# The last feed-forward network of a twelve-stage decoder: unrolled with two batches in flight, its weights and most tokens quantised during the attention before it

**Profiler page.** One profiled execution on the slowest core, in us unless ns is written; L12 is line 12 of the kernel. 1 busy time (PEld: TensorE's weight loads), 2 busy tenths in 40 slices (PEclk: granted clock), 3 DMA queues, 4 the chain that ended last, 5 costly groups with the idle time before them and its releaser, 6 DMA issues.

```text
span 2163.1 us, 34918 instructions
## 1 busy us (share of the span) xinstructions
PE 1633.6 (76%) x12474; PEld 1166.9 (54%) x12482; DVE 1440.8 (67%) x3279; ACT 1108.6 (51%) x2268; POOL 744.6 (34%) x895
## 2 busy tenths in 40 slices
PE   6588842539998888757778799989999978888422
PEld 5244431428876555536666667655579845555211
DVE  3576650257776996558988767859944574788586
ACT  4588820127665675157566345537744421566332
POOL 2345425368885022387887202220000100021100
PEclk9799855869999999857877899999999989999655
DMA  2200011100000000100000100000000000000000
GB/s 84 94 11 11 6 51 40 40 23 1 1 2 1 1 2 2 37 0 1 1 1 1 54 2 2 2 11 2 2 1 1 16 1 1 16 2 1 1 0 20
DMA packets 10278, 29.26 MB, mean 14 GB/s; under 512 B 2097, under 2 KB 6647, under 8 KB 9089
## 3 DMA queue, kind: packets, MB, share of 16 engines
q1 hardware_dynamic: 8066, 24.98, 3.2%
q0 software_dynamic: 2048, 2.12, 0.3%
HBM read 23.92 MB, written 5.24 MB: 13 GB/s over the span
## 4 chain that ended last, share of the span: by engine, by line
PE 39%; DVE 16%; issue 15%; POOL 14%; ACT 2%; DMA 0%; POOLq 0%; DVEq 0%; ACTq 0%
PE PS L1105 5%; PE PS L1187 4%; DVE negmax L2302 3%; PE PS L1247 3%; POOL big L733 3%; PE PS L1443 3%; PE PS L1454 3%; POOL big L721 2%; DVE V L2766 2%; POOL big L729 2%; PE PS L1579 2%; PE PS L1269 2%; PE PS L1679 1%; PE PS L1162 1%; PE PS L1261 1%
## 5 line engine op out<-in xcount | busy, mean ns | idle before, releaser
L1861 ACT ACTIVATE big<-PS 128x1024 f32<-128x1024 f32 (+1 forms) x256 | 248.3, 971 | 138.4 <-PE PS L1198 138.2
L2302 DVE TENSOR_REDUCE negmax<-PS 128x4 f32<-128x1024 f32 x192 | 234.6, 1222 | 43.8 <-PE PS L1187 42.6
L626 POOL TENSOR_TENSOR rstd<-veps,mhalf 128x2 f32<-128x2 f32 x80 | 57.3, 717 | 513.5 <-DVE veps L2181 512.9
L1187 PE MATMUL PS<-KS,QS 32*128 32x256 f32 (+1 forms) x1152 | 133.1, 317 | 46.9 <-DVE negmax L2302 40.5
L1187 PEld LDWEIGHTS PS<-KS,QS 32*128 32x128 f32 x1152 | 85.2, 186 | 122.0 <-DVE negmax L2302 91.7
L1198 PE MATMUL PS<-QS,KS 32*128 32x256 f32 (+1 forms) x1152 | 134.0, 320 | 1.0 <-ACT big L1861 1.0
L1247 PE MATMUL PS<-big,V 128*32 128x256 f32 (+1 forms) x2048 | 134.1, 380 | 0.0
L651 POOL TENSOR_TENSOR res<-resb,XB 128x256 f32<-128x256 f32 x24 | 17.4, 726 | 298.4 <-ACT resb L1931 298.4
L1917 ACT ACTIVATE KS<-PS,NB,W 128x256 fp32r<-128x256 f32 x160 | 81.6, 561 | 71.4 <-PE PS L1105 45.4
L2055 ACT ACTIVATE QT<-x_tok,rt 128x128 f32<-128x128 f32 x256 | 78.1, 387 | 74.2 <-PE PS L1568 74.2
L1579 PE MATMUL PS<-OT,SEL 16*128 16x256 f32 x256 | 79.4, 459 | 46.4 <-DVE V L2770 46.4
(11 more groups left out here) (414 smaller groups left out, 4648.7 us busy)
## 6 DMA issues: line engine op xcount, KB each, us to landing
W<-in_wpack SPq DMA_DIRECT2D x1, 4180.0 KB, 12.3
W<-in_wpack SPq DMA_DIRECT2D x1, 2836.5 KB, 9.3
W<-in_wpack SPq DMA_DIRECT2D x1, 2560.0 KB, 8.3
W<-in_wpack SPq DMA_DIRECT2D x3, 772.0 KB, 4.2
mask_i<-in_mask SPq DMA_DIRECT2D x8, 256.0 KB, 2.7
W<-in_wpack SPq DMA_DIRECT2D x1, 1798.0 KB, 6.9
x_tok<-in_x SPq DMA_DIRECT2D x1, 1024.0 KB, 4.9
ctxT<-in_ctx SPq DMA_DIRECT2D x1, 1024.0 KB, 7.4
```

Of the source, the lines that this page charges most:

```text
L1187: mm = nc.tensor.matmul(PS[:, MAXB[half], o], QS[r, bm % 2, tm, j * P:(j + 1) * P], KS[r, bm % 2, tm, k], start=not a.causal, stop=last)
L1861: nc.scalar.activation(PX[:, T % 2, 2 * p:2 * p + 2, 0:cols], PS[:, exp_banks(g)[0]:exp_banks(g)[0] + 2, 0:cols], ACT.Exp, scale=a.scale). ...
L2302: ins = nc.vector.tensor_reduce(negmax[:, h:h + 2, :].rearrange("p h j -> p (h j)"), banks.rearrange("p h (j k) -> p (h j) k", j=2), AX.X, ...
```

**Timings so far.**

- median of 3 runs: 2178.47 us (2162.87 to 2180.34)
- the profiled execution, its time / its span: 2164.77 us / 2163.1 us
- busy share of the span: TensorE 76%, VectorE 67%, ScalarE 51%, GpSimd 34%
- instructions: 34918
- mean granted TensorE clock: 0.866

**Task.**

```python
def _L3_ffn_ref(x, w_gate, w_up, w_down):          # hidden 128, inner 512
    def _weight_quant(w):
        scale = 1.0 / jnp.clip(jnp.mean(jnp.abs(w)), 1e-05)
        return jnp.clip(jnp.round(w * scale), -1.0, 1.0) / scale
    def _act_quant(x):
        scale = 127.0 / jnp.clip(jnp.max(jnp.abs(x), axis=-1, keepdims=True), 1e-05)
        return jnp.clip(jnp.round(x * scale), -128.0, 127.0) / scale
    def _bitlinear(x, w):
        return jnp.einsum('bsi,oi->bso', _act_quant(x), _weight_quant(w))
    gate = jax.nn.silu(_bitlinear(x, w_gate))
    up = _bitlinear(x, w_up)
    return _bitlinear(gate * up, w_down)
...
x = _layernorm(x + _L3_xattn_ref(x, ctx_1024, ctx_1024, mask_Bx1x1xS2_ff1, ...))
x = _layernorm(x + _L3_ffn_ref(x, L3_ffn_w_gate, L3_ffn_w_up, L3_ffn_w_down))
```

**Change tried.** L3f loses its loops and is written out over the eight batches: the wide multiplication of batch b is issued ahead of the turning and the narrow multiplication of batch b-1, and gated values, quantised rows, scales and residuals have two places. The hidden rows are quantised with one maximum for both tiles; the subtraction of the rounding constant moves to GpSimd, which also normalises all batches but the last, and the clamp at -128 is gone. The weights' means are taken at the start of L3x (steps -1 to 1), and their rounding and the quantisation of tiles 0 to 5 and 6 to 11 stand in steps 64 to 70 of L3x; tiles 12 to 15 follow inside L3f. Some `stream_on` calls of L3x are dropped, and the result is stored in two pieces. The new parts (what they replace in L3f is printed above):

```diff
+            sp.wait_ge(x_done, last_x - 2)
+            sp.dma_start(out[:, 0:12, :], x_tok[:, 0:12, :]).then_inc(out_sent, 16)
             sp.wait_ge(x_done, last_x)
-            sp.dma_start(out, x_tok[:, :, :]).then_inc(out_sent, 16)
-            sp.wait_ge(out_sent, 16)
+            sp.dma_start(out[:, 12:16, :], x_tok[:, 12:16, :]).then_inc(out_sent, 16)
+            sp.wait_ge(out_sent, 32)
 ...
+            def L3f():
+                n = "L3f"
+                def subtract(b):
+                    for j in range(2):
+                        pool.wait_ge(sem(f"{n}_gq"), 2 * b + j + 1)
+                        if b >= 2:
+                            pool.wait_ge(sem(f"{n}_mT_psum"), b - 1)
+                        nc.gpsimd.tensor_scalar(h_quantised(b, j), h_of(KT, b, j), MAGIC, 127.0, ALU.subtract, ALU.min)\
+                          .then_inc(sem(f"{n}_hq"), 1)
+                def normalise(b):
+                    inverse_root(n, b)
+                    pool.wait_ge(sem("rstd"), before(n, "rstd") + b + 1)
+                    for j in range(2):
+                        ins = nc.gpsimd.tensor_scalar(x_tok[:, 2 * b + j, :], (res, resb)[b % 2][:, j, :], mv[:, j, 0:1],
+                                                      rstd[:, j:j + 1], ALU.subtract, ALU.mult)
+                    ins.then_inc(x_done, 1)
+                for b in range(B):
+                    subtract(b)
+                    if b:
+                        normalise(b - 1)
+                inverse_root(n, B - 1)
 ...
                         if g < 0:
                             stream_on(MAXB[0], 4 * (g % 2))
+                        elif n == "L3x" and g == 0:
+                            pe.wait_ge(sem("L3f_wsum"), 1)
+                            nc.tensor.matmul(PS[:, OUTB, 0:3], onesf[:, :], rts[:, 4, 0:3], start=True, stop=True)\
+                              .then_inc(sem("L3f_wmean_psum"), 1)
                         elif g < PAIRS:
-                            stream_on(OUTB, 4)
+                            if n == "L3x":
+                                pe.wait_ge(sem("L3f_wmean"), 1)
+                            if n != "L3x" or g >= 3:
+                                stream_on(OUTB, 4)
                         elif g >= PAIRS * B:
                             stream_on(XB_BANK, 3)
-                if not a.clip:
+                if not a.clip and n != "L3x":
                     stream_on(XB_BANK, 10)
 ...
             def L3f():
                 n = "L3f"
                 idb = identb[:, :]
+                def turn(b):
+                    pe.wait_ge(sem(f"{n}_nq"), n_ready(b))
+                    if b:
+                        pe.wait_ge(sem(f"{n}_nT"), b)
+                    for j in range(2):
+                        mm = nc.tensor.transpose(PS[:, 6, :].bitcast(BF16)[:, j * P:(j + 1) * P],
+                                                 n_tok[:, (2 * b + j) * P:(2 * b + j + 1) * P], idb)
                     mm.then_inc(sem(f"{n}_nT_psum"), 1)
+                def widen(b):
+                    pe.wait_ge(sem(f"{n}_nT"), b + 1)
+                    for j in range(2):
+                        if b:
+                            pe.wait_ge(sem(f"{n}_up"), 2 * (b - 1) + j + 1)
                         for k in range(2):
+                            mm = nc.tensor.matmul(PS[:, 2 * j + k, :], n_turned(b)[:, j * P:(j + 1) * P], tern[:, k, :],
                                                   start=True, stop=True)
+                        mm.then_inc(sem(f"{n}_h_psum"), 1)
+                def turn_h(b):
+                    for j in range(2):
+                        pe.wait_ge(sem(f"{n}_hq"), 2 * b + j + 1)
                         for c in range(4):
                             mm = nc.tensor.transpose(PS[:, 4 + j, :].bitcast(BF16)[:, c * P:(c + 1) * P],
+                                                     h_quantised(b, j)[:, c * P:(c + 1) * P], idb)
                     mm.then_inc(sem(f"{n}_mT_psum"), 1)
+                def narrow(b):
+                    pe.wait_ge(sem(f"{n}_mT"), b + 1)
+                    if b:
+                        pe.wait_ge(sem("var"), before(n, "var") + b)
                     for j in range(2):
                         for c in range(4):
+                            mm = nc.tensor.matmul(PS[:, 7, j * P:(j + 1) * P],
+                                                  h_turned[:, (4 * j + c) * P:(4 * j + c + 1) * P],
                                                   tern[:, 2, c * P:(c + 1) * P], start=c == 0, stop=c == 3)
                     mm.then_inc(sem("y"), 1)
+                turn(0)
+                pe.wait_ge(sem(f"{n}_tern"), 1)
+                for b in range(B):
+                    widen(b)
+                    if b + 1 < B:
+                        turn(b + 1)
+                    if b:
+                        turn_h(b - 1)
+                        narrow(b - 1)
+                turn_h(B - 1)
+                narrow(B - 1)
 ...
+                def copy_n(b):
+                    act.wait_ge(sem(f"{n}_nT_psum"), b + 1)
+                    nc.scalar.copy(n_turned(b)[:, 0:S], PS[:, 6, :].bitcast(BF16)[:, 0:S]).then_inc(sem(f"{n}_nT"), 1)
+                def silu(b):
+                    for j in range(2):
+                        act.wait_ge(sem(f"{n}_h_psum"), 2 * b + j + 1)
+                        if b >= 2:
+                            act.wait_ge(sem(f"{n}_gq"), 2 * (b - 2) + j + 1)
+                        nc.scalar.activation(h_of(QT, b, j), PS[:, 2 * j, :], ACT.Silu,
+                                             scale=rts[:, 2, 2 * b + j:2 * b + j + 1]).then_inc(sem(f"{n}_silu"), 1)
+                def copy_h(b):
+                    act.wait_ge(sem(f"{n}_mT_psum"), b + 1)
+                    for j in range(2):
+                        ins = nc.scalar.copy(h_turned[:, 512 * j:512 * (j + 1)], PS[:, 4 + j, :].bitcast(BF16)[:, 0:512])
                     ins.then_inc(sem(f"{n}_mT"), 1)
+                copy_n(0)
+                for b in range(B):
+                    silu(b)
+                    if b + 1 < B:
+                        copy_n(b + 1)
+                    if b:
+                        copy_h(b - 1)
+                copy_h(B - 1)
 ...
+                        if n == "L3x":
+                            if g == -1:
+                                L3f_weight_sums()
+                            elif g == 1:
+                                L3f_weight_means()
+                            elif g == PAIRS * B:
+                                L3f_ternary(0)
+                                L3f_ternary(1)
+                            elif g == PAIRS * B + 2:
+                                L3f_ternary(2)
+                                L3f_quantise(0, 6)
+                            elif g == PAIRS * B + 6:
+                                L3f_quantise(6, 12)
 ...
+            def L3f_weight_sums():
+                dve.wait_ge(*loaded("L3f"))
+                for k, name in enumerate(("wg", "wu", "wd")):
+                    ins = nc.vector.tensor_reduce(rts[:, 4, k:k + 1], w(f"L3f_{name}"), AX.X, ALU.add, apply_absolute_value=True)
+                    if k < 2:
+                        line.did(ins)
+                line.wait()
+                ins.then_inc(sem("L3f_wsum"), 1)
+            def L3f_weight_means():
+                dve.wait_ge(sem("L3f_wmean_psum"), 1)
+                nc.vector.tensor_scalar(weight_mean, PS[:, OUTB, 0:3], 1.0 / (512 * 128), 1e-5, ALU.mult, ALU.max)\
+                  .then_inc(sem("L3f_wmean"), 1)
+                dve.wait_ge(sem("L3f_wmean"), 1)
+                line.step(nc.vector.reciprocal(weight_scale, weight_mean))
+            def L3f_ternary(k):
+                tmp = big[:, 6144:6656]
+                line.step(nc.vector.tensor_scalar(tmp, w(f"L3f_{('wg', 'wu', 'wd')[k]}"), weight_scale[:, k:k + 1], 1.0, ALU.mult, ALU.min))
+                line.step(nc.vector.tensor_scalar(tmp, tmp, -1.0, MAGIC, ALU.max, ALU.add))
+                ins = nc.vector.tensor_scalar(tern[:, k, :], tmp, MAGIC, None, ALU.subtract)
+                if k < 2:
+                    line.step(ins)
+                else:
+                    ins.then_inc(sem("L3f_tern"), 1)
+                    dve.wait_ge(sem("L3f_tern"), 1)
+            def L3f_quantise(first, last):
+                dve.wait_ge(x_done, base["L3f"] - B + last // 2)
+                x = x_tok[:, first:last, :]
+                part, inv = rts[:, 0, first:last], rts[:, 1, first:last]
+                tmp = big[:, 6144 + first * P:6144 + last * P]
+                line.step(nc.vector.tensor_reduce(part, x, AX.X, ALU.max, apply_absolute_value=True))
+                line.step(nc.vector.tensor_scalar(part, part, 1e-5, 1.0 / 127, ALU.max, ALU.mult))
+                line.step(nc.vector.reciprocal(inv, part))
+                for k in range(2):
+                    line.did(nc.vector.tensor_scalar(rts[:, 2 + k, first:last], part, weight_mean[:, k:k + 1], None, ALU.mult))
```

(112 more changed lines are left out.)

54 lines of the change are left out of this document (1 added, 53 removed).

**After the run.** Faster: a run takes 3.3% less time than it did.

The changed kernel takes 2104.47 us (median of 4 runs, 2095.38 to 2110.96) against 2179.40 us (median of 4, 2162.87 to 2180.43) of the kernel before on the same chip: 0.967 of the time, 95% interval 0.9605 to 0.9735, so 72 us less (58 to 86). The prediction, 2098 us in a range of 2080 to 2118, holds it. The profiled execution took 2110.96 us, span 2109.2 us.

A forecast was written before the change was run, and what follows sets the result against it. The last network was taken as one unsaturated chain through four engines, VectorE longest; moved work and periods of 6.3 instead of 14.9 us bring the store 75 us earlier: 2103 from the median, 2088 from the fastest, taken as 2098, range 2080 to 2118.

The forecast's parts named there:

- VectorE should bind at 6.3 us, the other engines carry 4 to 5 us each: Last network's loop: VectorE sets the period, 6.3 us per batch with hand-overs; each other engine has 4 to 5 us.
- 5.8 us of VectorE work: Last network, per batch: what remains of VectorE's 12.4 us (99.0 / 8) after passes, tokens' quantisation, normalising and merged steps go.
- The loop from one wide multiplication to the second next: Last network: this dependency loop was put at 10.5 us for two batches, so it would not bind.
- GpSimd, now in every batch's chain, is slowed by VectorE beside it: Last network, strongest opposite case: 16 us batches, no overlap, 13 us moved lengthen attention; about 2195 us; slower by over 1%: 0.02.
- The tail: End of the last network: near 6 us to the store, after seven periods of 6.3 us.
- Some 3 us still delay the attention: Of about 13 us moved into the attention, some 3 lengthen it: weight sums at its start, second token group before last outputs.
- The moved work: Ahead of the first gated product: 14.3 us, nearly all VectorE work; about 13 move into the attention's drain, about 6 stay.
- The sum: First gated product at about 2025, then 6 us, seven periods of 6.3, tail near 6: store near 2083, 75 us earlier.

The follow-up runs named there:

- run 2097: No follow-up run: 2097 us is the time the traces' 66 us give from the lowest run of the kernel before, 2162.87 us; measured was 2095.4.

**Why the prediction was right, and which steps missed.**

**The outcome** (2104.5 us where 2098 was forecast, in a range of 2080 to 2118) came by the mechanism forecast: a chain of four engines, one batch at a time, became two overlapping ones, and work was taken out of the network. The network, from the end of the attention to the last store, went from 132.6 to 60.1 us. With the overlap alone undone it took 100.7 us, so 40.6 us of the 72.5 are the overlap of two batches: this is the main cause of the result. With everything that was moved into the attention put back into the network it took 75.7 us, so 15.6 are the move. The rest, 72.5 - 40.6 - 15.6 = 16.3 us, is what is left for the shorter loop, 2.4 us per batch (14.94 to 12.56 us with one batch in flight): the quantisation of the tokens is no longer between hidden rows and residual, and the turning of the next tokens is done ahead. This last share is a difference, no run isolates it, and the other two were each measured with the rest of the change in place; taken in another order the shares would differ.

**"VectorE should bind at 6.3 us, the other engines carry 4 to 5 us each."** This step missed, and that the number came out near (the gated products came every 6.5 us) is luck. GpSimd bound, without idle time, at 6.8 us per batch. Beside some 0.8 us for the inverse root and 1.7 for normalising, the 4 to 5 us forecast leave about 2 for the two passes that subtract the rounding constant, and these take 1.94 us each. Two runs show it. With one of the two passes on VectorE, a batch took a steady 6.39 us and GpSimd waited 1.22 us in each. With the pass written as addition and multiplication it took 698 ns and a batch 5.66 us, now bound by VectorE, which waited for no other engine in six batches; 5.8 us of VectorE work had been counted. (The 99.0 us that this count starts from hold some rounding ahead of the loop: 72.5 us in six batches make 12.1 us per batch, not 12.4.) The loop from one wide multiplication to the second next, forecast at 10.5 us for two batches, did not bind either: at VectorE's pace two batches took 11.3 us in that run. A warning stood in the kernel before, in whose groups of instructions on GpSimd these three stand (count | busy us, mean ns | idle us before):

```profile
L676 POOL TENSOR_SCALAR cap<-mask_i 128x512 f32<-128x512 int32 x8 | 15.5, 1936 | 15.5 <-DMA mask_i<-in_mask 14.9
L679 POOL TENSOR_SCALAR cap<-cap 128x512 f32<-128x512 f32 x8 | 4.9, 617 | 0.7
L687 POOL TENSOR_SCALAR KT<-QT 128x1024 f32<-128x1024 f32 x64 | 66.6, 1040 | 90.5 <-DVE QT L2321 71.1 <-ACT big L1883 18.3
```

The first is a comparison and a multiplication, the second an addition and a multiplication over the same 512 columns, the third a minimum and a maximum over 1024. Looking at the first two one takes the integer input for the cause; but with fp32 on both sides the subtraction still took 1949 ns, and with the change from fp32 to bf16 kept, addition and multiplication took 698 ns. So it is what the pass computes (its operations with their constants), and not its type. Which of subtraction and minimum is the slow one no run separates; the third row shows that a minimum need not be. The Trainium skill (GPSIMD Engine Reference, Elementwise — side-by-side cycle accounting) gives 769 ns for a tight loop over 512 elements as its best case. The traces don't quite agree: addition and multiplication took 617 and 698 ns, less than that, and the pass of subtraction and minimum 2.5 times the 769 ns (1942 ns).

**"GpSimd, now in every batch's chain, is slowed by VectorE beside it."** This, the forecast's way to the other side, did not come about. In the changed kernel the 16 passes with the subtraction took 1.92 to 2.09 us each, and the last of them, which began at 2096.3 us while VectorE was idle for 4.9 us, took 1.92 as well.

**The tail.** From the last gated product to the store 12.3 us were implied (the last of seven periods of 6.3, and 6 to the store), and 15.7 were measured. The last pair of subtractions starts 2.4 us behind VectorE's multiplication (2094.31 - 2091.90) where the first pair started 0.57 us behind it, because GpSimd is still normalising the batch before, and it takes 3.9 us. With the pass of 698 ns the same tail is 2097.08 - 2085.83 = 11.3 us. The table loads of ScalarE, 14 of 1283 ns in the network before and one after, were not in the sum and rightly so: behind both loads of the batch looked at ScalarE still waited for TensorE, 1.02 and 0.38 us. The Trainium skill (ScalarE: Activation LUTs, What ACT_TABLE_LOAD costs) states about 1283 ns for one load, and the trace agrees with 1283 ns.

**"Some 3 us still delay the attention."** Mis-sized: 6.4 us in the trace of the changed kernel. About 1.4 us are the second group of tokens, ahead of the last outputs on VectorE, as forecast: from the statistics of the last batch but one to the end it takes 11.9 us instead of 10.4, at a clock of 1.00 in both, and 10.4 again with nothing moved. The other 5 are a step that the prediction didn't have: the change drops the unread multiplications of three steps at the start of the attention, TensorE was busy for 3.59 of the 6 us in which its clock began to fall, and the clock was at half, 1.2 GHz, in the 12 us behind. The ninth maximum over scores on VectorE began 36.2 us after the start of the attention instead of 31.2, and 31.5 with those multiplications back. The Trainium skill says it in the same sense (TensorE: Matmul & The Clock Gate, What's actually happening): "the default state is throttled, and activity releases the throttle"; this trace agrees, with 0.50 where the unread multiplications were gone and 1.00 where they were back. The sums and their waits, forecast as the cost at that place, are worth at most about 1.1 us: with the multiplications back the ninth maximum begins at 31.5 us with the sums and at 30.3 without. The kernel before, with no sums there either, stands at 31.2, so most of this is within what one code shows from trace to trace.

**The moved work.** Forecast was that most of the 14.3 us ahead of the first gated product would go. It did (the first gated product begins 1.3 us before the attention ends), though these 14.3 us were not "nearly all VectorE work": VectorE was busy for 9.3 of them and waited 3.65 for the Silu. Less the 6.4 us by which the attention grew, the 15.6 us of the move leave 9 us in these traces. That is rough: an attention with the code of the kernel before, but for ten unread multiplications behind its last step, took 192.2 us in one trace where the kernel before took 187.2, at a lower clock. No run puts those ten back.

**The sum.** On the time axis of the kernel before, the store was forecast at 2083 and came at 2104.34 - 12.34 = 2092.0 us (12.34 us is the later start of the attention). The 9 us are 1.9 between the first and the last gated product, 3.4 in the tail and the rest in the attention. From the median of 2179.4 us the 66 us of the traces give 2113, from the lowest run 2097; measured were 2104.5 and 2095.4. So the store came 9 us later than forecast on this axis, and that the median lies only 6.5 us from 2098 is in part luck: it depends on how the four runs of each kernel fell into the two groups 15 us apart.

**What to carry to other kernels.**

When a loop is a chain through several engines and none is near full, put two iterations in flight before anything is shaved from one: 40.6 us came from the order of the same instructions alone. When a pass is moved to another engine, look for a row with that engine, that width *and that pair of operations*: with the same shape and types two pairs differed by a factor of 2.8 here. And when unread multiplications are dropped to make room, look at the granted clock right behind them, since they may be what the next stretch lives on.

**What was not expected of the hardware.**

- A GpSimd pass of 128x512 takes 617 to 698 ns with addition and multiplication and 1.94 us with subtraction and minimum, whether it writes bf16 or fp32 (1942 and 1949 ns); a comparison with multiplication takes 1936 ns, and a minimum with a maximum 1040 ns over 1024 columns. Why some of them are slow stays open.
- The clock of TensorE in a stage whose code is unchanged differs from trace to trace. From 1800 to 1820 us, in L3a, the stage ahead of the attention (busy us of TensorE, its weight loads, VectorE, ScalarE, GpSimd, then the granted clock), kernel before:

```profile
1800.00:1820.00 20.00, 20.00 (x102) 12.92 (x103) 8.21 (x16) 1.65 (x4) 1.01 (x1) 1.00 0.00 1
```

  and changed kernel:

```profile
1800.00:1820.00 20.00, 18.47 (x54) 11.00 (x53) 7.03 (x17) 1.65 (x4) 1.01 (x1) 0.60 0.00 1
```

  In the eight kernels traced the clock of this stretch is 1.00 twice and 0.60 to 0.66 six times. From 1740 us up to the attention it comes to 12.3 us, and it hides differences of 3 to 9 us in the whole time.
